# Eight consecutive tokens per partition for x, and a strided transposed copy, in a chain of four conditional layers

**Profile.** The page is one execution under the profiler, slowest core; times in us unless marked ns, Lnnn a source line. Parts: engine busy times, 40 slices in busy tenths (PEclk is TensorE's granted clock), DMA queues, the critical chain, the costliest instruction groups (busy, mean ns, idle before and its releaser), DMA issues.

```text
span 83.5 us, 2199 instructions
## 1 busy us (share of the span) xinstructions
PE 72.3 (87%) x529; PEld 61.1 (73%) x529; DVE 49.4 (59%) x192; ACT 49.7 (59%) x162; POOL 44.9 (54%) x144
## 2 busy tenths in 40 slices
PE   2999899999799999599999999796999999999000
PEld 2973499999599999499999999694544466898000
DVE  0676987714545249468585849475880032759990
ACT  1536935367629665657979697654478563738620
POOL 6679976057447466636666573343085701754830
PEclk9999997599999999999999999999999999999996
DMA  0742899500774856625263500000000000000232
GB/s 7 212 106 33 290 272 307 160 0 0 183 252 99 253 178 167 224 75 139 108 177 132 143 16 0 0 8 0 0 0 0 0 0 0 0 0 0 67 120 69
DMA packets 7726, 7.93 MB, mean 95 GB/s; under 512 B 1439, under 2 KB 4866, under 8 KB 7714
## 3 DMA queue, kind: packets, MB, share of 16 engines
q1 hardware_dynamic: 7382, 7.63, 31.4%
q0 software_dynamic: 112, 0.14, 0.7%
q10 hardware_dynamic: 220, 0.03, 0.2%
HBM read 7.27 MB, written 0.52 MB: 93 GB/s over the span
## 4 chain that ended last, share of the span: by engine, by line
PE 58%; DMA 11%; DVE 11%; issue 5%; SPq 5%; POOL 3%; ACT 2%; DVEq 1%
PE bank L467 11%; PE bank L480 10%; PE bank L518 9%; DMA wg<-in_L_cond_expert_W,dom_idx 5%; DMA wi_st<-in_L_cond_Wi 5%; PE bank L428 5%; PE bank L398 4%; PE bank L440 2%; PE bank L441 2%; PE bank L535 2%; PE bank L523 2%; PE bank L524 2%; DMA dom_i<-in_itok_B 2%; POOL rstd L1044 2%; PE bank L538 2%
## 5 line engine op out<-in xcount | busy, mean ns | idle before, releaser
L633 ACT ACTIVATE hT<-bank,vecT 128x128 f32<-128x128 f32 x56 | 16.1, 375 | 5.7 <-PE bank L467 5.5
L467 PE MATMUL bank<-xs,wi_st 128*128 128x128 f32 x112 | 15.1, 278 | 0.9 <-DMA wi_st<-in_L_cond_Wi 0.9
L480 PE MATMUL bank<-wo,hT 128*128 x112 | 14.9, 276 | 0.0
L467 PEld LDWEIGHTS bank<-xs,wi_st 128*128 128x128 f32 x112 | 13.6, 192 | 1.5 <-DMA wi_st<-in_L_cond_Wi 1.3
L480 PEld LDWEIGHTS bank<-wo,hT 128*128 128x128 f32 x112 | 13.6, 192 | 0.0
L398 PE MATMUL bank<-ident 128*128 128x128 f32 x66 | 10.9, 314 | 1.6 <-POOL ident L987 1.6
L620 ACT ACTIVATE x2T<-bank,vecT 128x32 f32 x28 | 8.4, 376 | 5.5 <-PE bank L492 4.0
L398 PEld LDWEIGHTS bank<-ident 128*128 128x128 f32 x66 | 9.5, 220 | 2.6 <-POOL ident L987 1.6
L1061 POOL COPY xs<-x1T 128x32 f32 x54 | 9.1, 213 | 3.0 <-ACT x1T L608 2.0
L848 DVE TENSOR_SCALAR z<-bank,mv,rstd 128x128 f32<-128x128 f32 x14 | 5.7, 410 | 8.3 <-POOL rstd L1069 6.1
L649 ACT ACTIVATE h<-bank,vecT 128x512 f32<-128x512 f32 x10 | 6.9, 687 | 4.6 <-PE bank L518 2.4
(11 more groups left out here) (151 smaller groups left out, 137.7 us busy)
## 6 DMA issues: line engine op xcount, KB each, us to landing
wi_st<-in_L_cond_Wi SPq DMA_DIRECT2D x14, 256.0 KB, 2.8
x_tok<-in_x SPq DMA_DIRECT2D x2, 256.0 KB, 3.2
out_x<-y SPq DMA_DIRECT2D x4, 128.0 KB, 1.8
w<-in_L_cond_w_sr SPq DMA_DIRECT2D x1, 128.0 KB, 2.3
w2s<-in_L_cond_w_sr SPq DMA_DIRECT2D x1, 128.0 KB, 2.7
w<-in_L_cond_w_nr SPq DMA_DIRECT2D x1, 64.0 KB, 2.6
w<-in_L_cond_w_tsr SPq DMA_DIRECT2D x1, 64.0 KB, 2.3
w_last<-in_L_cond_w_nr SPq DMA_DIRECT2D x1, 64.0 KB, 2.8
```

Of the source, the lines that this page charges most:

```text
L467: last = T.matmul(up_chunk(w, c), wi_st[:, w % 3, c * P:(c + 1) * P], xs[:, w % NXS, :], start=True, stop=True)
L480: last = T.matmul(o, hT[:, w % 2, c * P:(c + 1) * P], wo[:, bass.ds(e, 1), c, :], start=False, stop=(c == NC1 - 1))
L633: last = V.activation(hT[:, w % 2, c * P:(c + 1) * P], up_chunk(w, c), ACT.Gelu, bias=vecT[:, bass.ds(e * NC1 + (R_BI + c), 1)])
```

**Starting point.**

- time, median of 3 runs: 85.9 us (85.74 to 86.78)
- time of the profiled execution: 85.31 us
- span of the profile: 83.5 us
- mean granted TensorE clock: 0.97
- TensorE busy (matmul): 72.3 us, 87%
- VectorE busy: 49.4 us, 59%
- ScalarE busy: 49.7 us, 59%
- GpSimd busy: 44.9 us, 54%
- DMA packets, and those under 512 B, under 2 KB: 7726; 1439, 4866
- `x_tok<-in_x`, two issues: 256 KB each, landed 3.2 us after issue

**Task.**

```python
def _L0_cond_ref(hidden_states, domain_id, ...):            # domain adapter, layer norm
    residual = hidden_states
    hidden = gelu(einsum('bsd,ad->bsa', hidden_states, down_W) + down_b)
    expert_out = einsum('bsa,boa->bso', hidden, expert_W[idx]) + expert_b[idx][:, None, :]
    hidden = where(valid, expert_out, hidden) + domain_emb[idx][:, None, :]
    x = einsum('bsa,da->bsd', hidden, up_W) + up_b + residual
    return layernorm(x) * ln_gamma + ln_beta
x = _L0_cond_ref(x, itok_B_0_15, ...)    # 16 experts of 32x32
x = _L1_cond_ref(x, itok_B_0_7, ...)     # 8 experts, 128 -> 512 -> 128, gelu, residual, layer norm
x = _L2_cond_ref(x, itok_B_0_2, ...)     # one of three small networks, residual, layer norm
x = _L3_cond_ref(x, condB_theta, condB_phi)   # rotation of neighbouring columns by two angles
```

**Modification.** The load gives partition p the tokens 8p to 8p+7 instead of the tokens p, 128+p, 256+p and so on, so that a half of the load reads 2 KB in a row for each partition, where it read four pieces of 512 B. The transposed tile t then holds the tokens t, 8+t, 16+t, ..., and the copy puts them into `xT` with a stride of 8 columns. A half of the load no longer is a half of the tokens, so both matmuls of the down projection wait for both copies. `xT` has the same content after both copies as before.

```diff
-        x_view = x.rearrange("(t r) s d -> (r s) t d", r=BT)
+        x_view = x.rearrange("b s d -> (b s) d").rearrange("(p t) d -> p t d", t=NT)
+        xT_view = xT.rearrange("d (p t) -> d t p", t=NT)
         out_view = out.rearrange("(t r) s d -> (r s) t d", r=BT)
...
             pe.wait_ge(small_ready, 1)
             for h in range(2):
-                pe.wait_ge(xT_ready, h + 1)
+                pe.wait_ge(xT_ready, 2)
                 T.matmul(bank[2 + h][0:A, :], downT[:, :], xT[:, h * HC:(h + 1) * HC],
                          start=True, stop=True).then_inc(hid_psum, 1)
...
             for h in range(2):
                 act.wait_ge(xT_psum, h + 1)
-                V.copy(xT[:, h * HC:(h + 1) * HC], bank[h][:, :]).then_inc(xT_ready, 1)
+                V.copy(xT_view[:, h * HALF:(h + 1) * HALF, :], tiles(h)).then_inc(xT_ready, 1)
```

**Forecast.** The prediction took the gathered expert weights, through wgT, to bound the start of the expert products, then TensorE to 18.7 us; 0.0 to 0.2 us added there made about +0.1, 86.0 us, no change, range 85.1 to 87.1 us.

**Outcome.** The edit cost 0.91% of the run time.

| | before | after |
|---|---|---|
| time, median of 20 runs | 86.42 us (84.95 to 88.22) | 86.81 us (85.74 to 87.88) |
| ratio after to before | | 1.0091, 95% interval 1.0048 to 1.0134 |
| profiled execution, time and span | 85.31 us, 83.5 us | 86.62 us, 84.8 us |
| mean granted TensorE clock of the profile | 0.970 | 0.941 |
| DMA packets; under 2 KB | 7726; 4866 | 6958; 3842 |

By the ratio the kernel became slower by 0.9%, about 0.8 us; the medians of all 20 runs lie 0.39 us apart, 0.5%. The ratios in this document leave out the slowest, disturbed runs on both sides, so they are not quotients of the medians. The load itself took 768 packets fewer (6958 against 7726), and x landed 0.3 us sooner. Yet the expert products started later.

A forecast was written before the change was run, and what follows sets the result against it.

The forecast's parts named there:

- has its own issue at 3.22 us and should land as before: Gather of the expert weights, start of the chain: issue and landing unchanged, taking 3.97 us from 3.22 us.
- I take the strided copy to cost as much as the plain one: Second copy into xT, before the down projection: 0.59 us as before, done at 7.61 us; no row showed it.
- the x side's sum: TensorE's fillers before the expert products: 10.10 us, about 0.5 later, less up to 0.22 for x: 10.4 to 10.6.
- the doubled copy: Rival: a second copy taking twice its time adds 0.6 us, 86.6 us; no own chance, slower overall 0.07.
- The added wait: First down projection product, started at 7.10 us: held for the second copy until 7.61 us, some 0.5 us later.
- the x side's 0.3 us of slack: TensorE's idle time before the expert products at 10.41 us: 0.32 us by which the x side may be late.
- The earlier x: First transposes, which waited 0.22 us for x: an earlier landing gives the x side at most 0.22 us.
- The clock: Rival: low TensorE clock lasting through the other nine or ten L440/L441 pairs adds 2.0 us, 87.9 us; slower overall 0.07.

**Why the prediction was wrong.**

The main cause of the measured outcome: the gather of the expert weights, which the critical path goes through, landed later because small packets of the broadcast loads of the angles and the condition now ran in front of and beside it. In the two profiles it took 4.48 us instead of 3.97, VectorE's scaling of these weights then fell behind a zero fill on GpSimd and took 1.34 us instead of 0.74, and the expert products started 0.93 us later (11.34 against 10.41); the kernel was measured 0.9% slower (ratio 1.0091, 1.0048 to 1.0134). With the three broadcast loads issued later, and all of the change kept, the gather took 3.1 us, the products started at 10.32 us, and the ratio to the kernel before was 0.990 (0.981 to 0.999). The kernel before was not run with that move; it might have gained from it too, so these runs do not show what the change is worth once the loads are out of the way.

**The gather "has its own issue at 3.22 us and should land as before": this step failed.** The issue stayed at 3.23 us. What changed is what ran on the DMA engines at the time of its first packets. x in 2 KB pieces landed 0.3 us sooner, and the small loads behind it on the same queue were issued 0.14 us sooner and landed sooner too (theta 3.3 us after its issue instead of 4.2). From 4.8 to 5.3 us, that queue moved 20 small packets and the gather none, where before it moved 6 and the gather 8. That the packets, and not the 2 KB form, are what delays it was shown from both sides: with the 2 KB load kept and the broadcasts later it landed at 6.5 us, and with the 512 B load kept and one broadcast of 128 packets issued 0.8 us earlier it took 4.9 us. How a few per cent of DMA busy time can cost the gather 0.5 us was not measured. The Trainium skill, page "DMA: Bandwidth & Descriptors", section "Queues, rings and completion order", says that each DMA engine takes turns between its queues and finishes a whole packet of descriptors before it switches. The trace agrees so far as both queues moved packets in one stretch, from 5 to 7 us 45 of the gathers and 171 of the small loads; how long a turn was, no run here shows.

**The meeting of VectorE and GpSimd was not in the prediction at all.** In the kernel before VectorE's scaling started 0.08 us ahead of GpSimd; a landing 0.5 us later reversed that, and GpSimd's fill, started 0.15 us earlier, held the scaling for 0.6 us. With GpSimd's fills taken away the same scaling took 0.62 us. Put another way, the prepared weights (wgT) stood behind one of GpSimd's two fills before (the next step, on the diagonal, took 0.81 us instead of 0.28) and behind both after. How late the gather was did not matter beyond that: with the new load and plain copies it landed another 0.3 us later, and the products started at the same time (11.32 us). The meeting follows from the late gather; with the fills moved away and the gather still late, the products started at 10.98 us, and the ratio was 1.012 (1.006 to 1.018), not told apart from the 1.009 of the whole change.

**"I take the strided copy to cost as much as the plain one" was mis-sized.** It took 1.10 us instead of 0.59, so the down projection started 0.92 us later, not 0.5, and the identity matmuls that fill TensorE's wait behind it ended at 10.99 us, not 10.4 to 10.6. With plain copies and the rest of the change they ended at 10.42 us, inside that forecast; so this is the term of the x side's sum that was off, by about 0.57 us. The prediction had named the doubled copy as a rival, at 0.6 us in the total. It did not set the outcome: the products waited another 0.35 us for wgT, plain copies with the new load left the kernel at 1.020 (1.014 to 1.027; why above the whole change is open), and strided copies with the old load measured 86.01 us beside 86.03. It does stand next in line: with GpSimd's fills moved away, the products started at 10.98 us, where those identity matmuls ended. The Trainium skill, page "SBUF — State Buffer", section "Door 1: The DMA port swizzle", says that SBUF is accessed in lines of 16 bytes and that each access to a new line costs extra. Here neighbouring elements are written 32 bytes apart, and the trace agrees in that the copy took longer, 1.10 against 0.59 us; no run here tried another stride, so that the lines are the cause is not shown.

**The added wait was forecast as nearly free, and that held.** Alone it measured 1.002 (0.995 to 1.009). Its profile had quick transposes of x, so how much of the x side's 0.3 us of slack the wait takes was not seen in it.

**The earlier x was forecast to give at most 0.22 us**, and this held in kind: TensorE's first transposes started at 4.32 instead of 4.45 us, 0.13 us sooner. The prediction stopped there. It asked what an earlier x gives its own reader, and not what the loads behind x would do with the time.

**The clock was named as the strongest way to a slower time**, by 2.0 us if the low level lasted. In the two profiles it did differ (0.50 against 1.00 from 17.2 to 19.4 us), and from the start of the expert products to the squares of the layer norm behind them the chain took 9.45 us instead of 8.88 (20.79 - 11.34, 19.29 - 10.41), 0.57 us more and not 2.0. So part of the 1.3 us between the two profiles' spans (84.8, 83.5) is the clock's. But the kernel with only the added wait showed the same long low stretch while it was not slower than before beyond its interval. So the clock makes runs differ, and was not shown to be moved by the change.

The predicted 86.0 us and its range of 85.1 to 87.1 us held the median of 86.81 us, but the forecast was no change with 0.0 to 0.2 us at the start of the expert products, and the measured shift there was 0.93 us. That the range held the time is due to its width, not to the path that was forecast.

**What to carry to other kernels.**

A transfer that gets faster lets everything queued behind it run sooner. Before calling an earlier landing harmless, list the loads behind it in the same queue and ask which critical transfer they will now meet; broadcast loads of 128 small packets belong behind the transfer that the chain waits for. Where VectorE and GpSimd both have work near a landing, look at which of them starts first: here the order hung on 0.08 us, and reversing it made the scaling 0.6 us longer.

**What the runs showed of the hardware.**

- A load with next to no bytes can hold up a larger one: q1's small packets took 5.8% of the DMA engines' time from 5 to 7 us in the changed kernel, 5.0% in the one with the loads later and 4.4% in the kernel before; the gather took 4.48, 3.1 and 3.97 us. What counted was when they ran.
- ScalarE's copy of 128x512 floats from PSUM took 0.59 us with a contiguous target and 1.07 to 1.11 us with a target stride of 32 bytes, in every profile that had it.
- VectorE's scaling of 32x1024 floats, when GpSimd's fill had started first, ended 0.54 to 0.55 us after the fill in three profiles, though it had started at 7.73, 8.07 and 8.17 us; with the fills taken away it took 0.62 us.
- GpSimd's fill of 1x1024, one partition, took 0.94 us, as long as that of 128x1024 (0.95 us), and 1.37 us beside VectorE's work on the gathered weights.
- The first four transposes of x took 1.11 us in some executions and 0.71 us in others, at a granted clock shown as 1.00 in both. So the x side itself moves by 0.4 us from run to run, and a theory about it can't be judged from one profile.
